# Embedding bags: gathers that add in the DMA, a shared PSUM copy, three groups in a row, and 19 counted features

**Trace summary.** How to read it: one execution, slowest core, us unless ns; L and a number is a source line. 1 busy time by engine, 2 the same in 40 slices (tenths; PEclk the granted TensorE clock), 3 DMA queues, 4 the chain that set the end, 5 groups by cost and what they waited for, 6 DMA issues and landing times.

```text
span 1726.4 us, 30293 instructions
## 1 busy us (share of the span) xinstructions
PE 1108.2 (64%) x10155; PEld 739.6 (43%) x10155; DVE 984.0 (57%) x3014; ACT 998.5 (58%) x1549; POOL 744.4 (43%) x705
## 2 busy tenths in 40 slices
PE   3557107795673917668587496575838558574998
PEld 1334005463442615435355264343515335343667
DVE  9636005684571916557376376473827538363895
ACT  5456007694663917648476385564827548454995
POOL 5723770417254172453455427264362533555010
PEclk9878558797785958879688698787968769677899
DMA  3302111231221313132233132231313122222220
GB/s 134 130 20 76 23 25 45 65 124 41 84 82 26 117 41 97 48 84 80 60 94 110 25 117 54 73 94 41 106 38 112 52 53 91 65 81 53 68 78 10
DMA packets 67936, 121.55 MB, mean 70 GB/s; under 512 B 32689, under 2 KB 34454, under 8 KB 67856
## 3 DMA queue, kind: packets, MB, share of 16 engines
q1 hardware_dynamic: 44640, 99.21, 18.1%
q0 software_dynamic: 22016, 20.93, 6.7%
q10 hardware_dynamic: 1200, 0.67, 0.1%
HBM read 79.67 MB, written 4.80 MB: 49 GB/s over the span
## 4 chain that ended last, share of the span: by engine, by line
PE 36%; another core or an unknown queue 25%; DVE 22%; ACT 8%; issue 6%; DMA 2%; DVEq 0%; SPq 0%; ACTq 0%
PE sums L420 23%; PE pairs L410 13%; ACT counts L389 8%; DVE onehot_j L582 7%; DVE onehot_p L580 3%; DVE table L596 3%; DVE gathered L644 3%; DVE table L604 3%; DMA table<-tables 2%; DVE pooled L624 0%; DVE is_nan L614 0%; DVE onehot_p L566 0%; DVEq L642 0%; DVE gathered L617 0%
## 5 line engine op out<-in xcount | busy, mean ns | idle before, releaser
L389 ACT ACTIVATE counts<-pairs 128x588 fp8e3<-128x588 f32 x1548 | 997.2, 731 | 704.0 <-remote 442.6
L350 POOL DMA_INDIRECT rows<-tables,row_now x576 | 605.7, 1052 | 518.1 <-issue 518.1
L420 PE MATMUL sums<-table,counts 128*128 128x192 bf16 x7056 | 811.4, 265 | 0.4 <-ACT counts L389 0.4
L410 PE MATMUL pairs<-onehot_j,onehot_p 64*128 64x294 bf16 x3096 | 394.4, 315 | 605.2 <-ACT counts L389 360.5
L420 PEld LDWEIGHTS sums<-table,counts 128*128 128x128 fp8e3 x7056 | 614.8, 103 | 181.7 <-issue 157.3
L580 DVE TENSOR_TENSOR onehot_p<-ramp,p_of 128x256 bf16<-128x256 f16 x756 | 216.1, 286 | 630.9 <-PE pairs L410 277.6
L410 PEld LDWEIGHTS pairs<-onehot_j,onehot_p 64*128 64x128 bf16 x3096 | 124.7, 96 | 792.4 <-issue 534.4
L582 DVE TENSOR_SCALAR onehot_j<-ramp,j_of 128x296 bf16<-128x296 f16 x1512 | 397.5, 295 | 0.0
L360 POOL DMA_INDIRECT out_gathered<-gathered,place_now x56 | 70.8, 1264 | 414.9 <-DVE gathered L617 402.1
L596 DVE TENSOR_TENSOR table<-table 128x448 f32<-128x448 f32 (+1 forms) x180 | 143.5, 797 | 37.9 <-DMA table<-tables 37.6
L604 DVE TENSOR_TENSOR table<-table 128x448 f32<-128x448 f32 (+1 forms) x180 | 143.5, 797 | 0.0
(11 more groups left out here) (46 smaller groups left out, 47.8 us busy)
## 6 DMA issues: line engine op xcount, KB each, us to landing
table<-tables SPq DMA_DIRECT2D x126, 448.0 KB
rows<-zeros SPq DMA_DIRECT2D x56, 640.0 KB, 4.0
rows<-tables,row_now POOLq DMA_INDIRECT x576
out_counted<-pooled SPq DMA_DIRECT2D x18, 128.0 KB
sorted_records<-records,rank POOLq DMA_INDIRECT x56
row_now<-sorted_records SPq DMA_DIRECT2D x56, 10.5 KB, 3.0
out_gathered<-gathered,place_now POOLq DMA_INDIRECT x56
rows<-lookup_ids SPq DMA_DIRECT2D x1, 731.0 KB, 8.3
```

What stands on the lines that cost most here:

```text
L350: nc.gpsimd.indirect_dma_start(out=rows[:, k, l * E:(l + 1) * E], out_offset=None, in_=table_rows, in_offset=bass.IndirectOffsetOnAxis(ap= ...
L389: nc.scalar.activation(dst, src, ACT.Copy, scale=HALVED, saturate=False).then_inc(counts_saved, 1)
L410: last = nc.tensor.matmul(pair(h, i)[:, t, 0:WIDE], onehot_p[64 * t:64 * t + 64, s, k, :, x], onehot_j[64 * t:64 * t + 64, s, i + 1, 0:WID ...
L420: last = nc.tensor.matmul(sums[h][:, k * PARTS * E:(k + 1) * PARTS * E], counts[h][:, j, k * P:(k + 1) * P], parts[:, :, j, :, 1], start=( ...
```

**Starting point.**

| what | before |
| --- | --- |
| time, median of three | 1738.31 us |
| the profiled execution | 1728.22 us, span 1726.4 us |
| busy TensorE / VectorE / ScalarE / GpSimd | 1108.2 / 984.0 / 998.5 / 744.4 us |
| mean granted TensorE clock | 0.786 of full speed |
| HBM over the span | 49 GB/s |
| chain that ended last: TensorE / VectorE / ScalarE | 36% / 22% / 8% |
| chain: another core or an unknown queue | 25% |

**Computes.**

```python
B, F, V, L, E = (512, 32, 12500, 20, 64)
flat = tables.reshape(F_ * V_, E_)
emb = flat[ids + offs]
mask = (jnp.arange(L_) < lengths[..., None]).astype(emb.dtype)
pooled = jnp.einsum('bfle,bfl->bfe', emb, mask)
out = pooled.reshape(Bq, F_ * E_)
return jnp.nan_to_num(out)
```

**Patch.**

- A gather of position 1 and later adds its rows to the tile's sum in SBUF, in the DMA (`compute_op=ALU.add`). There are no buffers of rows, no refills, and no reduction on VectorE. All 52 tiles have their sums in SBUF at once.
- The gathers go by position (level), over all tiles that are full at it, instead of tile by tile; a gather waits for the one of the same tile at the level before. The tiles that are partly full at a level (one or two, above position 16 up to four) are taken by 44 gathers of their own into `end_rows`, which VectorE adds to `end_sums` in stages from feature 11 on.
- VectorE cleans four tiles at a time, at stages of features 16 to 18, and behind them; GpSimd stores all of them behind all gathers.
- The copy of one group in each odd stage, 7 of a feature's 86, goes from ScalarE to VectorE (`save_shared`).
- TensorE takes three groups and then the products of three, instead of two and two (`BESIDE`), and waits for the copy of the very bank it writes.
- M is 19 instead of 18, so 13 features are gathered, in 52 tiles.
- SyncE waits for the sorted records before it reloads the table for feature 1; before, it waited after that reload.

```diff
-M = 18
+M = 19
 TRIO = 3
 GROUP = 2 * TRIO
 SETS = 3
 PARTS = 3
 CHUNKS = 7
 PER_CHUNK = 6
-BESIDE = 2
+BESIDE = 3
 AHEAD = 2
-BUFFERS = 8
-SLOTS = BUFFERS // 2
-PUT_AT = 2
+CLEANED = 4
+FETCHED = 4
+BRANCHES = (1, 16, 2), (17, 3, 4)
+ENDS = sum(levels * size for _, levels, size in BRANCHES)
+ENDS_AFTER = 3
+ADD_ENDS = 11
+SHARED_GROUP = 2
 CUTS = {3: (0, 0, 1), 4: (1, 0, 1), 5: (2, 0, 2), 6: (2, 1, 2), 7: (3, 0, 2), 8: (3, 1, 2), 9: (4, 0, 1),
         10: (5, 0, 2), 11: (5, 1, 2), 12: (6, 0, 1)}
-ADDS = (0, 5, 8, 13), (2, 6, 11)
-FIRST_ADD = 2, 8
+CLEANS = {(16, 2): 0, (16, 6): 1, (16, 9): 2, (16, 13): 3, (17, 2): 4, (17, 6): 5, (17, 9): 6, (17, 13): 7,
+          (18, 2): 8, (18, 6): 9, (18, 9): 10, (18, 13): 11}
 READ_FIRST, READ_SECOND, CLEAN = 1, CHUNKS + 1, CHUNKS + 3
 SKIP = 1 << 22
...
-        row_now = sb("row_now", [P, BUFFERS, RECORD], I32)
-        rows = sb("rows", [P, BUFFERS, L * E], F32)
...
+        lookups = sb("lookups", [P, max(4 * N, (TILES + ENDS) * E)], F32)
         zeros = sb("zeros", [P, L * E], F32)
+        end_sums = sb("end_sums", [P, TILES, E], F32)
+        end_index = sb("end_index", [P, ENDS], I32)
+        end_tile = sb("end_tile", [P, ENDS], I32)
         records = sb("records", [P, TILES, RECORD], I32)
-        gathered = sb("gathered", [P, BUFFERS * E], F32)
-        place_now = sb("place_now", [P, BUFFERS], I32)
+        sorted_now = sb("sorted_now", [P, TILES, RECORD], I32)
...
+        order = [(h, c, i) for h in range(2) for c, i in
+                 [(0, -1)] + [(c, i) for c in range(CHUNKS) for i in range(PER_CHUNK)]]
+        def by_dve(h, c, i):
+            return i == SHARED_GROUP and (h * CHUNKS + c) % 2 == 1
+        dve_share = [sum(by_dve(*g) for g in order[:n]) for n in range(2 * GROUPS + 1)]
+        DVE_SHARE = dve_share[-1]
+        def saved(f, n):
+            return f * (2 * GROUPS - DVE_SHARE) + (n - dve_share[n]), f * DVE_SHARE + dve_share[n]
...
+            def fill_zeros():
+                w = zeros.shape[1]
+                for at in range(0, (TILES + ENDS) * E, w):
+                    n = min(w, (TILES + ENDS) * E - at)
+                    sp.dma_start(lookups[:, at:at + n], zeros[:, 0:n]).then_inc(gathered_zero, 16)
+            def fetch_end_index(s):
+                l, _ = ends[s]
+                t = sp.value_load(end_tile[0:1, s:s + 1], min_val=0, max_val=TILES - 1)
+                with nc.allow_non_contiguous_dma(reason="one index per partition"):
+                    sp.dma_start(end_index[:, s:s + 1], sorted_now[:, bass.ds(t, 1), l]).then_inc(end_index_in, 16)
+            def fetch_records(x):
+                tiles = slice(x * FETCHED, (x + 1) * FETCHED)
+                sp.dma_start(sorted_now[:, tiles, :],
+                             sorted_records.rearrange("(t p) n -> p t n", p=P)[:, tiles, :]).then_inc(records_in[x], 16)
...
-            for t in range(BUFFERS):
-                fill_zeros(t)
+            fill_zeros()
+            sp.wait_ge(records_out, 16 * TILES)
+            for x in reversed(range(TILES // FETCHED)):
+                fetch_records(x)
             for f in range(1, M):
                 for stage in range(STAGES):
-                    if (f, stage) in added_at:
-                        refill(added_at[f, stage] + BUFFERS)
                     if stage < CHUNKS:
                         reload(f, stage)
-                    if (f, stage) == (1, CHUNKS):
-                        sp.wait_ge(records_out, 16 * TILES)
-                        for t in range(BUFFERS):
-                            fill_records(t)
                     if stage == CLEAN + 1:
                         store(f - 1)
-            for t in range(LEFT, TILES):
-                refill(t + BUFFERS)
+                    if (f, stage) == (1, CHUNKS):
+                        for x in range(TILES // FETCHED):
+                            sp.wait_ge(records_in[x], 16)
+                    if f == 2 or (f, stage) == (3, 0):
+                        for s in range(3 * (stage + (f - 2) * STAGES), min(ENDS, 3 * (stage + (f - 2) * STAGES) + 3)):
+                            fetch_end_index(s)
...
-            def gather(b, k):
-                pool.wait_ge(buffer_ready[k], b * 32 + 32)
-                pool.sem_inc(fill_begun, 1)
-                n = pool.value_load(depth[0:1, bass.ds(b + column(k), 1)], min_val=1, max_val=L)
+            pool.wait_ge(gathered_zero, 16 * (-(-(TILES + ENDS) // L)))
+            def gather(t, l):
+                if l:
+                    pool.wait_ge(landed[t], 16 * l)
+                    nc.gpsimd.indirect_dma_start(
+                        out=gathered[:, t * E:(t + 1) * E], out_offset=None, in_=table_rows,
+                        in_offset=bass.IndirectOffsetOnAxis(ap=sorted_now[:, t, l:l + 1], axis=0),
+                        compute_op=ALU.add).then_inc(landed[t], 16)
+                else:
+                    nc.gpsimd.indirect_dma_start(
+                        out=gathered[:, t * E:(t + 1) * E], out_offset=None, in_=table_rows,
+                        in_offset=bass.IndirectOffsetOnAxis(ap=sorted_now[:, t, 0:1], axis=0),
+                        bounds_check=last_row, oob_is_err=False).then_inc(landed[t], 16)
+            def gather_level(l, size):
+                n = pool.value_load(full[0:1, l:l + 1], min_val=0, max_val=TILES)
                 with ExitStack() as deeper:
-                    for l in range(L):
-                        if l:
-                            deeper.enter_context(pool.If(n > l))
-                        nc.gpsimd.indirect_dma_start(
-                            out=rows[:, k, l * E:(l + 1) * E], out_offset=None, in_=table_rows,
-                            in_offset=bass.IndirectOffsetOnAxis(ap=row_now[:, k, l:l + 1], axis=0),
-                            bounds_check=last_row, oob_is_err=False).then_inc(rows_in[k], 16)
-            def put(b, x):
-                pool.wait_ge(gathered_ready, b * 2 + (x + 1))
-                pool.sem_inc(fill_begun, 1)
-                for k in range(x * SLOTS, (x + 1) * SLOTS):
+                    for t in reversed(range(TILES)):
+                        if (t + 1) % size == 0:
+                            deeper.enter_context(pool.If(n > TILES - 1 - t))
+                        gather(t, l)
+            def gather_ends():
+                pool.wait_ge(end_index_in, 16 * ENDS)
+                for s in range(ENDS):
                     nc.gpsimd.indirect_dma_start(
-                        out=out_gathered, out_offset=bass.IndirectOffsetOnAxis(ap=place_now[:, k:k + 1], axis=0),
-                        in_=gathered[:, k * E:(k + 1) * E], in_offset=None).then_inc(gathered_stored[x], 16)
-            def body(b, first):
-                for k in range(BUFFERS):
-                    if not first and k % SLOTS == PUT_AT:
-                        put(b - 1, k // SLOTS)
-                    gather(b, k)
-            body(0, True)
-            with pool.Fori(1, BODIES) as b:
-                body(b, False)
-            for x in range(2):
-                put(BODIES - 1, x)
-                pool.wait_ge(gathered_stored[x], 16 * SLOTS * BODIES)
+                        out=end_rows[:, s * E:(s + 1) * E], out_offset=None, in_=table_rows,
+                        in_offset=bass.IndirectOffsetOnAxis(ap=end_index[:, s:s + 1], axis=0),
+                        bounds_check=last_row, oob_is_err=False).then_inc(ends_in, 16)
+            for t in reversed(range(TILES)):
+                if t % FETCHED == FETCHED - 1:
+                    pool.wait_ge(records_in[t // FETCHED], 16)
+                gather(t, 0)
+            for l0, levels, size in BRANCHES:
+                for l in range(l0, l0 + levels):
+                    gather_level(l, size)
+                    if l == ENDS_AFTER:
+                        gather_ends()
+            def put(x):
+                pool.wait_ge(gathered_ready, x + 1)
+                for t in range(x * CLEANED, (x + 1) * CLEANED):
+                    nc.gpsimd.indirect_dma_start(
+                        out=out_gathered, out_offset=bass.IndirectOffsetOnAxis(ap=sorted_now[:, t, L:L + 1], axis=0),
+                        in_=gathered[:, t * E:(t + 1) * E], in_offset=None).then_inc(gathered_stored, 16)
+            for x in range(BATCHES):
+                put(x)
+            pool.wait_ge(gathered_stored, 16 * TILES)
         @block.scalar
         def _(act):
...
-                g = PER_CHUNK * c + (i + 1)
                 act.wait_ge(counted, group(f, h, c, i) + 1)
-                dst = counts[h][:, :, g * GROUP:(g + 1) * GROUP].rearrange("p j (t b) -> p j t b", t=2)
-                src = pair(h, i)[:, :, 0:WIDE].rearrange("p t (j b) -> p j t b", b=TRIO)
-                nc.scalar.activation(dst, src, ACT.Copy, scale=HALVED, saturate=False).then_inc(counts_saved, 1)
+                nc.scalar.activation(counts_of(h, c, i), pair_of(h, i), ACT.Copy, scale=HALVED, saturate=False).then_inc(counts_saved, 1)
```

(152 more changed lines are left out.)

2 lines of the change are left out of this document (removed).

**Predicted.** Bound by two chains of about equal length: counting, 988 + about 45 + 26 = 1060 us, and GpSimd's gathers and stores, 105 + 900 + 91 = 1096 us. With some waits on landings 1110 us, range 1055 to 1230.

**Effect.** Run time went down by 24.9%.

The kernel after takes 1307.17 us (median of ten runs, 1298.08 to 1309.75); before it took 1736.67 us (ten runs) beside it. The ratio is 0.7515, 95% interval 0.7486 to 0.7545: 430 us less. The forecast was 1110 us, range 1055 to 1230. The profiled execution of the kernel after has a span of 1306.2 us.

What follows compares the result with a forecast made beforehand.

Steps and rivals of the forecast that it cites:

- the counting in 1060 us: Counted features: 19 x 52 = 988 us, with about 45 us of slow start and 26 us of tail.
- 45 us of slow start: Start of the counting: about 45 us added to the 988 us of features, called an estimate.
- GpSimd's gathers and stores in 1096 us: GpSimd's chain: gathers 900 us at 1.65 each from about 105 on, 52 stores at 1.75 each: 105 + 900 + 91.
- VectorE's 255 us of waits at the one-hots: Kernel before, VectorE: read as standing for gathered rows that haven't landed, with nothing counted meanwhile.
- GpSimd's 402 us: Kernel before, GpSimd: stands 402 us for VectorE before it stores sums.
- The counting should run undisturbed: Counted part: 56 reductions leave VectorE and no gathered sum is looked at before feature 16, so nothing disturbs it.
- 52 us a feature: Counted part, 19 features: 52 us each, against 53.7 in the undisturbed stretch of the kernel before.
- ScalarE's seven copies fewer: ScalarE loses 7 of a feature's 86 groups; VectorE pays some 0.6 us for each copy.
- fewer switches of TensorE: TensorE switches less often, part of the step from 53.7 to 52 us a feature.
- The tail: End of the counting chain: 26 us added after the 988 us of features and the slow start.
- The way to the other side: Adding gathers holding GpSimd 3 us each: 545 x 3 + 200 = 1835 us, slower than before; chance of slower 0.04.

**Why the direction was right and the size wrong.**

The forecast of 1110 us came from two chains: the counting in 1060 us (19 features of 52 us, 45 us of slow start and 26 us of tail), and GpSimd's gathers and stores in 1096 us.

**What made the kernel faster was not what I said.** I read VectorE's 255 us of waits at the one-hots as waits for gathered rows that hadn't landed, and GpSimd's 402 us as waits for VectorE's sums. The 402 us are such waits, but the sums were late because VectorE does them between its one-hots and stood with the counting. The 255 us lie at the one-hots and are put down to a releaser that the profile can't name; at the sums, where VectorE does wait for rows, it stood 0.5 us. ScalarE, which never touches gathered rows, had 442.6 us of the same kind. They are late signals of TensorE: a pair of matmuls of 0.43 us began at 192.42 us, and ScalarE's copy of it only at 258.03. This happens while GpSimd issues plain indirect DMAs every 1.3 us. The main cause is shown by one edit: the kernel before with nothing changed but that its gathers add in the DMA (and fetch a row for empty positions too), which makes GpSimd take 1.64 us instead of 1.05 for each, went from 1742.34 to 1357.05 us, 385 of the 435 us between it and the kernel after. The other way round, the kernel after with plain gathers, which leaves out the adding, took 1886.79 us, more than before. And that it is the pace was shown by plain gathers slowed by a small write: 1286.78 us at 1.7 us apart, 1710.54 us at 1.42, one run each. That the time fell as I had said was largely luck: I expected it from waits for rows, and those were not there. The 56 reductions off VectorE, the order by level, the shared copy and the nineteenth feature share the remaining 50 us; which of them earns it was not tried. With plain gathers all of them together cost 144 us (1886.79 against 1742.34), so their worth hangs on the pace.

**"The counting should run undisturbed" was the step that cost most.** I took it that without waits for rows nothing would hold it up. But 200 indirect DMAs of the kernel after are still plain: the scatter of the records, position 0, the partly full tiles and the stores. At the steady 0.71 us a copy, the first 190 us hold 80 copies, 57 us of work, so 133 us are lost where I had put 45; from 430 to 500 us, beside the 44 gathers of partly full tiles, 20 copies are 14 us of work, so 56 us are lost. That is 88 + 56 = 144 us that the sum lacked. Paced by a write of 0.68 us ahead of each plain DMA, the first 190 us held 156 copies instead of 80, which is 54 of the 88 us, and the second standstill went. In that paced kernel VectorE also stood 33.8 us for the table of feature 1, which the change has SyncE reload behind the sorted records; the forecast put this order at nothing, and what it costs by itself was not tried.

**52 us a feature was too little: it is 56.1.** 845 copies in 600 us, 79 a feature. That is 19 x 4.1 = 78 us. The before's undisturbed 40 us gave 53.7 us a feature, and I took a gain from ScalarE's seven copies fewer and from fewer switches of TensorE. Neither came: with two groups in a row instead of three the time was 1307.86 us against 1307.17, and with no gathers beside it the rate was nearly the same, 143 copies in 100 us, so gathers don't explain it either. What does set the 56 us was not isolated; TensorE is at 95%, ScalarE at 89% and VectorE at 89% there. An untried candidate is the copy that moved to VectorE: no run puts it back. It took 0.77 us where I had put 0.6, and from 600 to 1100 us VectorE waited 48.0 us at it for TensorE.

**The tail was right, the end was not.** The last 26 us, behind the last copy, are as forecast. But from 1100 to 1280 us, where VectorE cleans the gathered sums and GpSimd stores them, 222 copies took 180 us instead of 158: 22 us that the sum didn't have; what of them is the cleaning and what the plain stores was not separated. Together 1060 + 144 + 78 + 22 = 1304 us, where the span is 1306.2.

**GpSimd's gathers ended 100 us later than I said, and it did not matter.** I put 545 gathers at 1.65 us each, from 105 us on, so their end at 1005; they ended at 1108. There were 546, 450 of them adding, at 1.65 + 0.3 = 1.95 us each where I had 1.65, and 96 plain ones at about 1.35. It was not the limit in the kernel after: GpSimd waited 110 us for VectorE at the stores. It becomes one as soon as it is slowed. With the plain DMAs paced, its last gather began at 1214.8 us and the kernel took 1321.65 us, though the standstills were gone.

**The way to the other side** that I named, gathers that add and hold GpSimd 3 us each, was wrong in size (1.65 us) and in sign: that they are slower to issue than plain ones is what makes them good here.

**What to carry to other kernels.**

Where several engines stand at once for a releaser that the profile can't name, look at what is issued at that time, not at what the waiting code waits for, and compare an engine that has no part in the suspected transfer. GpSimd's indirect DMAs in a close row can stop TensorE's handshakes with the others. Before the algorithm is changed, try a short write on GpSimd between two of them (0.51 us here, for starts 1.65 us apart or more; 0.25 us was too little), or the form that takes longer to issue. Slowing an engine that is about to be the last on the chain gives back what it brings.

**What the runs showed of the hardware that I had not expected.**

- The pace of GpSimd's plain indirect DMAs decides, and in these runs it turns between 1.42 and 1.65 us from start to start. Copies of ScalarE in a stretch of 100 us full of plain gathers: 3 to 11 at 1.30, 20 to 70 at 1.42, 130 to 134 at about 1.7 from 600 us on, and 141 to 144 with none at all. It holds for gathers; the scatter of the records and the gathers of partly full tiles behaved alike when paced. A standstill outlasts its burst: in the kernel after, the copies came back 17 us behind the last plain gather at 168.6 us, and 9 us behind the one at 482.7. How a semaphore update of TensorE comes to be 65 us late is left open; no run looks into it. In these stretches the DMA engines are far from full (0.13 of their time, 25 GB/s, at 1.30 us apart).
- The standstill seems to feed itself. Beside a busy VectorE an indirect DMA holds GpSimd longer: in the kernel after, the scatter takes 2.44 us at 49.16 us, VectorE being busy 45.3 of the 46 us up to 66 us, and 0.96 us from 72 us on, when VectorE stands. So once the others stand, GpSimd issues at its fastest, 1.26 to 1.3 us apart, which should keep them standing; that last step is inferred, no run isolates it. The Trainium skill, "SBUF — State Buffer", section "SBUF: two separate sides", says that VectorE in some of its modes locks GpSimd out of a shared pair of ports, so that it cannot write descriptors; by that, the longer issue beside a busy VectorE is what one would see, and the trace agrees.
- TensorE's clock followed the standstills: the granted clock was 0.50, its level of 1.2 GHz, while 5 copies were made in 100 us, and 1.00, 2.4 GHz, in the undisturbed stretches. In the kernel before it was 0.786 on the mean; with adding gathers alone it rose to 0.886.
